# The rotated fields in HBM: overlapping reads of 16 blocks replaced by plain rows of 4 KB

### What does this kernel compute?

```python
# B=1024, F=32 fields, D=64; w0 (128, 32*32), w1 (128, 64*32)
hidden = x
for i, (w, b) in enumerate(zip(weights, biases)):
    z = einsum('bhd,bfd->bhfd', hidden, x).reshape(B, hidden.shape[1] * F, D)
    y = relu(einsum('bcd,oc->bod', z, w) + b[None, :, None])
    if i != n_layers - 1:
        hidden, direct = y[:, :size // 2, :], y[:, size // 2:, :]
    else:
        direct = y
    finals.append(direct)
return concatenate(finals, axis=1).sum(-1)
```

### Which lines change?

The source array `x_rots` gets another layout in HBM. Before, each chunk has 16 blocks of 16 rows of 2 KB (512 KB a chunk, 8.4 MB a core), and a load reads for each partition two neighbouring rows, so that the reads of neighbouring partitions overlap: partition p + 1 begins 2 KB behind partition p, and each load of a chunk begins two rows behind the one before. After, every pair of turns is stored for every partition: 128 rows of 4 KB for each of the four loads of a chunk (2 MB a chunk, 33.6 MB a core), and a load reads one contiguous stretch of 512 KB. Destination, bytes per load (128 pieces of 4 KB), order of issue and semaphores stay as they are. The array is built on the host, outside the device time.

```diff
-XBLOCKS, XPART = 16, P // 16
-XROWS = XPART + NROT
@@ load_rot(chunk, g), on SyncE
                 to = x_rot[:, chunk % XBUF, g * PAIR:(g + 1) * PAIR, :].rearrange("p t c -> p (t c)")
-                at = x_rots[bass.ds(chunk * XBLOCKS * XROWS + 1 + g * PAIR, 1), :]
-                sp.dma_start(to, bass.AP(at.tensor, at.offset, [[XROWS * C, XBLOCKS], [C, XPART], [1, PAIR * C]]))\
-                  .then_inc(s_rot[chunk % XBUF][g], 16)
+                sp.dma_start(to, x_rots[bass.ds((chunk * GROUPS + g) * P, P), :]).then_inc(s_rot[chunk % XBUF][g], 16)
@@ kernel(...), on the host
-    block = np.arange(XBLOCKS)[:, None]
-    first = block * XPART % QUAD + ROT_STEP * (block * XPART // QUAD)
-    rots = fields[:, :, ((first + np.arange(XROWS)) % FIELD).reshape(-1)]
+    turns = 1 + np.arange(NROT).reshape(GROUPS, 1, PAIR)
+    rots = fields[:, :, ((i + ROT_STEP * q)[None, :, None] + turns) % FIELD]
-    rots, rows, own = (np.ascontiguousarray(a).reshape(NCORES, -1, C) for a in (rots, rows, own))
+    rots, rows, own = (np.ascontiguousarray(a).reshape(NCORES, -1, n)
+                       for a, n in ((rots, PAIR * C), (rows, C), (own, C)))
```

### What does the profiler show before the change?

One profiled execution on the slowest core, in us unless ns is written; L12 is line 12 of the kernel. 1 busy time (PEld: TensorE's weight loads), 2 busy tenths in 40 slices (PEclk: granted clock), 3 DMA queues, 4 the chain that ended last, 5 costly groups with the idle time before them and its releaser, 6 DMA issues.

```text
span 276.7 us, 3357 instructions; the slowest of 8 cores (270.8 to 276.7 us)
## 1 busy us (share of the span) xinstructions
PE 252.5 (91%) x902; PEld 172.3 (62%) x902; DVE 226.6 (82%) x210; ACT 231.3 (84%) x496; POOL 225.1 (81%) x105
## 2 busy tenths in 40 slices
PE   6277839989999998999999999999999999999994
PEld 2123436757676766868577767677676767686672
DVE  0438708998987989999997998988999998899770
ACT  2449169798998899899989898999999898997970
POOL 1223337999899898989999989899789989997991
PEclk9565989999999999999999999999999999999999
DMA  7999999979794978959996969788887949301000
GB/s 157 223 241 202 208 267 234 237 174 235 177 246 114 233 163 171 215 109 237 220 226 164 227 129 235 164 204 200 181 213 156 217 114 233 89 0 30 18 0 9
DMA packets 18292, 47.57 MB, mean 172 GB/s; under 512 B 3200, under 2 KB 3424, under 8 KB 18272
## 3 DMA queue, kind: packets, MB, share of 16 engines
q1 hardware_dynamic: 18272, 47.35, 74.8%
HBM read 40.29 MB, written 0.10 MB: 146 GB/s over the span
## 4 chain that ended last, share of the span: by engine, by line
PE 37%; ACT 29%; issue 12%; DVE 10%; DMA 7%; SPq 2%; POOL 1%; ACTq 1%; DVEq 0%
PE y L417 17%; ACT zh L475 15%; PE y L407 11%; PE y L428 9%; DVE z L691 7%; ACT top L527 4%; DMA x_row<-x_rows 4%; ACT direct L507 3%; DMA raw_w1b<-w1b 3%; ACT hidden L498 3%; ACT hidden_ps L494 2%; DVE zl L280 1%; ACT row_ps L543 1%; DVE z_ps L691 1%; POOL zl L280 1%
## 5 line engine op out<-in xcount | busy, mean ns | idle before, releaser
L280 POOL TENSOR_TENSOR zl<-z,zh 128x1024 fp32r<-128x1024 f32 x89 | 210.7, 2400 | 23.7 <-ACT zh L475 23.6
L475 ACT ACTIVATE zh<-z 128x1024 fp32r<-128x1024 f32 x89 | 94.9, 1073 | 9.8 <-DVE z L691 9.2
L417 PE MATMUL y<-zh,w2h 128*128 128x512 f32 x184 | 83.9, 456 | 9.5 <-ACT zh L475 9.5
L417 PE MATMUL y<-zh,w2l 128*128 128x512 f32 x184 | 72.6, 395 | 0.0
L407 PE MATMUL y<-z,raw_w 128*128 128x512 f32 x144 | 67.9, 594 | 0.0
L691 DVE TENSOR_TENSOR z<-swapped_ps,x_rot 128x1024 f32<-128x1024 f32 x57 | 67.1, 1215 | 0.5 <-PE y L407 0.5
L691 DVE TENSOR_TENSOR z<-hidden_ps,x_rot 128x1024 f32<-128x1024 f32 x53 | 62.5, 1215 | 0.0
L280 DVE TENSOR_TENSOR zl<-z_ps,zh 128x1024 fp32r<-128x1024 f32 x31 | 37.8, 1220 | 24.3 <-ACT zh L475 24.1
L428 PE MATMUL y<-zl,w2h 128*128 128x512 f32 x184 | 55.8, 401 | 0.0
L417 PEld LDWEIGHTS y<-zh,w2h 128*128 128x128 f32 x184 | 34.8, 189 | 27.2 <-issue 12.0
L417 PEld LDWEIGHTS y<-zh,w2l 128*128 128x128 f32 x184 | 34.9, 190 | 12.2 <-issue 6.0
(11 more groups left out here) (37 smaller groups left out, 180.7 us busy)
## 6 DMA issues: line engine op xcount, KB each, us to landing
x_rot<-x_rots SPq DMA_DIRECT2D x64, 512.0 KB, 8.2
x_row<-x_rows SPq DMA_DIRECT2D x16, 256.0 KB, 10.1
swapped<-hidden SPq DMA_DIRECT2D x32, 64.0 KB, 2.1
swapped<-hidden SPq DMA_DIRECT2D x16, 128.0 KB, 2.4
sq_parts<-sq_high SPq DMA_DIRECT2D x28, 64.0 KB, 5.2
raw_w<-w SPq DMA_DIRECT2D x4, 256.0 KB, 13.0
sq_parts<-sq_low SPq DMA_DIRECT2D x14, 64.0 KB, 5.4
x_sq<-x_own SPq DMA_DIRECT2D x3, 256.0 KB, 6.1
```

The lines of the kernel that those rows point to most:

```text
L280: eng.tensor_tensor(zl[:, slot(step), :], from_z, zh[:, slot(step), :].bitcast(F32), ALU.subtract).then_inc(s_low[step.kind], 1)
L417: mm = pe.matmul(y, w[:, step.k * PAIR + j, :], zh[:, slot(step), j * C:(j + 1) * C], start=step.first() and j == 0 and w is wh, stop=Fals ...
L475: act.activation(zh[:, slot(step), :], from_z, ACT.Copy).then_inc(s_high, 1)
```

### What were the times without the change?

| | |
|---|---|
| median of 3 runs (lowest to highest) | 278.44 us (276.54 to 278.84) |
| the profiled execution's own time | 278.47 us |
| its span, slowest of 8 cores | 276.7 us (cores 270.8 to 276.7) |
| busy: PE, DVE, ACT, POOL | 252.5, 226.6, 231.3, 225.1 us |
| DMA: packets, bytes, mean rate | 18292, 47.57 MB, 172 GB/s |
| queue q1, share of 16 engines | 74.8% |
| `x_rot<-x_rots` loads | 64 of 512 KB, median 8.2 us from issue to landing |
| `x_row<-x_rows` loads | 16 of 256 KB, median 10.1 us |
| idle of DVE before `z<-row_ps,x_rot`, released by DMA `x_rot<-x_rots` | 13.2 us |
| idle of ACT before `row_ps<-x_row`, released by DMA `x_row<-x_rows` | 10.5 us |

### Did it help?

Run time went down by 1.4%.

| | before | after |
|---|---|---|
| median (lowest to highest), 4 runs each | 277.89 us (276.54 to 278.84) | 273.98 us (272.93 to 274.68) |
| profiled execution: its own time, span of its slowest core | 278.47, 276.7 us | 274.68, 272.9 us |
| spans of its cores | 270.8 to 276.7 us | 267.9 to 272.9 us |
| busy: PE, DVE, ACT, POOL | 252.5, 226.6, 231.3, 225.1 us | 251.6, 226.4, 230.9, 225.1 us |

The kernel is faster: after over before is 0.9858, 95% interval 0.9822 to 0.9893, which is 3.9 us. The engines' busy times differ by at most 0.9 us; what is gone is idle time. In some executions, whatever the kernel, the cores of a die show a lower granted clock and the time is some per cent longer; the medians of the experiments' table include such executions, the ratios and intervals leave them out.

A forecast was written before the change was run, and what follows sets the result against it. Queues were taken to bound the start, compute engines the rest from about 40 us. With packets nearly unchanged and about 1 us either way at the start, the sum was 278.4 plus or minus 1; predicted 278.3 us, range 273.5 to 284.

The forecast's parts named there:

- the sum behind the forecast: Whole kernel: start gives back or costs about 1 us, steady part unchanged, so 278.4 plus or minus 1 us.
- What bounds the kernel, and where: DMA queues bound the start (share 0.96 at 20 to 40 us), compute engines from about 40 us (TensorE 69.14 of 70).
- Packets of the same number and nearly the same duration: x_rot loads: still 128 pieces of 4 KB each, same places and order; only where HBM is read moves.
- The sensitivity: Start of the kernel: contiguous reads 5% quicker give back about 1 us, 5% slower cost about 1 us.
- the two transfers on the chain: Start: first weights, 8.41 us, and a row load behind x_rot loads, 11.62 us; only these answer to the loads' rate.
- The other side: Start and 80 to 220 us: lost locality, packets 25% longer, 5.0 plus 5.6 us more, 289 us; slower by over 1%: 0.24.
- The likeliest case given, within 1%: Whole kernel: time within 1% of the kernel before, chance 0.54.
- faster by over 1%: Whole kernel: time more than 1% below the kernel before, chance 0.22.

### Why was the prediction half right?

The kernel got 1.4% faster (ratio 0.9858, 0.9822 to 0.9893), 273.98 us against 278.3 forecast with a range of 273.5 to 284. That the time lies in the range, 0.5 us from its lower edge, is owed to the range's width: the sum behind the forecast was 278.4 plus or minus 1. The main cause: a three-level source pattern (16 blocks of 8 reads of 4 KB, with a gap behind each block) made the kernel's whole DMA queue slow, a two-level one does not (the median 4 KB packet took 276 ns before and 159 after), and the kernel waits for that queue in its first 37 us.

**What bounds the kernel, and where: right.** The prediction said that the queues bound it up to about 40 us and the compute engines from there on. The chain of waits (the work that ended last, followed back) is 3.78 us ahead when the row load issued at 22.94 us has landed, 3.79 us ahead 35 us later, and the spans differ by 3.8. With the plain array for the loads of chunks 0 to 2 alone, 12 of 64, the ratio was 0.9839 (0.9788 to 0.9889), all of the gain, though the DMA share between 80 and 150 us was 0.85 there and 0.59 with the full change.

**"Packets of the same number and nearly the same duration": the number right, the duration wrong.** This is the step that failed. There are 8192 packets of 4 KB as before, but their mean went from 277 to 199 ns and their median from 276 to 159. The prediction compared where HBM is read and the bytes of each piece, found them much alike, and passed over the source pattern's own shape, three nested levels against a contiguous stretch. The trace before had a sign of it: one in ten of the 4 KB packets took 165 ns or less. Between 30 and 40 us the queue was full and moved 266 GB/s on the slowest core; after the change the same window shows 348.

**Which property it was.** Not the overlap: with 128 reads that each share 2 KB with the next, in a two-level pattern, the median packet was 159 ns and the queue's share 56.3 to 62.4% on the eight cores, against 55.8 to 63.1% with the change and 73.1 to 74.8% before. (The time of that kernel was 0.9915 of the kernel before, and whether overlap costs a part of the 3.9 us stays open.) Not the start of the reads (shifted by 2 KB: 56.5%), not the distinct bytes (four loads of the same 512 KB: 56.3%), not the distance of 32 KB between blocks (36 KB: 73.8%, still slow). With plain rows that overlap nowhere, but with an unused row after each eight so that the pattern keeps three levels, the share was 74.0%, the mean packet 275 ns and the time 278.85 us beside 277.88 of the kernel before (one execution each). The three-level kernels also show the longer issue, at least 536 ns and a median of 582 where the two-level ones have medians of 458 to 494 and a shortest of 327 to 334. A three-level load also reads 16 separate stretches of HBM and a quick one a single stretch. Loads of 2 KB rows with gaps between them, in two levels, are in every kernel (the second layer's weights) and were issued in 443 ns at the shortest after the change, with packets of 84 ns around them; large loads of that form were not run, so levels and gaps are not fully separated.

Why three levels are slow inside the hardware isn't shown. What the traces add is that the transfers beside the loads slow down too: 2 KB packets, none of which the change touches, took 148 ns in the mean before and 120 after, and with the padded three-level rows 147. That fits something that all transfers of the queue share rather than slow reads of this one array, but no run measured what. The Trainium skill, "DMA: Bandwidth & Descriptors", section "Why a DMA increments its semaphore by 16 and not by 1", says that the number of engines a copy is split over is the largest, up to 16, that divides the slowest dimension of both of its patterns. By that rule both forms, with 16 and 128 there in the source and 128 in the destination, are spread over 16 engines, and the traces agree as far as they show it: 2945 four-byte packets on the slowest core in either, which is 16 for each of the queue's 184 transfers and one more. So it is not that engines were left out.

**The sensitivity: right in kind, its size for so large a move somewhat too high.** The prediction let the two transfers on the chain, 8.41 + 11.62 = 20.0 us, follow the packets' duration, 1 us for 5%. Packets 28% shorter (199 for 277 ns) would give 5.6 us by that, and the mean over all eight cores, 207 for 274 ns, 4.9 us; 3.78 were measured. Of these the row load gave 1.23 (11.62 to 10.39), the issues between the hidden rows' transfers and it 0.31, and the stretch up to the first transfer of hidden rows 2.24. In that stretch another wait took the chain's place: ScalarE waited for the first quarter of the second layer's weights, landed at 16.53 us, before it could take the hidden rows. The term for the issues, 0.31 us, was not in the sum at all.

**The other side.** The strongest counter-case, four times the distinct bytes losing locality in HBM and 25% longer packets, 289 us, did not come: the packets got shorter, and reading a quarter of the bytes four times over left them as they were with the change (share 56.3%). The likeliest case given, within 1%, did not come either; faster by over 1% had been given 0.22.

### What carries over to other kernels?

A DMA whose source (or its packets) looks fine by size can still keep the queue about a quarter longer at work (here 73.9% for 58.3% in the mean of the eight cores) because its access pattern has one nesting level more: compare the duration of one packet with the shortest of that size in the trace (here 276 ns in the median where a tenth took 165 or less), before a full queue is taken for the hardware's limit. An array laid out so that a load has two levels cost memory alone here (33.6 for 8.4 MB a core); overlapping reads, where they fit a two-level pattern, had packets as quick as plain ones. Before a few per cent of queue share are put down to a change, compare the same core, or all of them: one kernel's cores lay between 55.8 and 63.1%. Before counting a quicker transfer as a gain, find in the chain of waits the last place where a transfer ends a wait: here all of the 3.8 us were made by loads issued in the first 30 us, and the 52 later ones could be left as they were. And when an experiment rewrites a pattern, look at the issue time to see whether it really ran in that form.

### What did the hardware show that was not expected?

- Three levels in the source pattern (and so 16 separate stretches of HBM): 4 KB packets of 255 to 276 ns in the median, core by core, against 159 ns on every core with two, at the same bytes, piece size and destination.
- In one execution whose loads change from two levels to three, the median 4 KB packet went from 159 ns (first 40 us) to 274 ns (60 to 220 us).
- The slowness is the queue's: 2 KB packets of untouched transfers went from 148 to 120 ns in the mean, the four-byte ones from a median of 14 to 9 ns.
- A three-level pattern whose levels lie end to end was as quick as the two-level one (share 56.6%, issue 488 ns in the median, 333 at the shortest).
- With quick packets the slowest core's queue moved 348 GB/s between 30 and 40 us while the other cores loaded too; before the change the eight cores moved 244 to 276 in that window.
- Reads that share half of their bytes with the next one, in two levels, left the packets as they were: median 159 ns, on core 4 a mean of 227 ns with overlap and 232 without.
- The cores of one execution differ: after the change core 4 had a mean 4 KB packet of 232 ns where the others had 194 to 212.
